# Attention stage of a fused layer: half of the probability transposes moved from TensorE to the transfer engines, with Q, rope and output banks rearranged

## What was changed

For units 36 to 117 the first row's probabilities are transposed by `dma_start_transpose` on the SyncE queue, one transfer for each row, from SBUF to SBUF; TensorE transposes the second row only, in batches of eight 128 by 128 tiles instead of batches of four tile pairs, always in bank ptb[0]. From unit 64 on these batches stand in slots 2 and 4 (and 1, where there is a third), and ScalarE copies all of them out, VectorE none. The copied tiles land in every second 128 columns. A(V) waits for both the copies and the transfer. For heads 32 to 58 the Q projection is spread over four slots instead of two, and squaring, root mean square and rope come later. Outputs 2 to 14 and 31 to 39 use bank ps[7] of their own, with the waits that kept them and the queries apart left out.

```diff
...
     s_ptr = sem("p_batches_transposed")
+    s_pdma = [sem("first_rows%d_transposed_by_dma" % i) for i in range(4)]
     s_pev = [sem("p_batches_evicted_by_scalar"), sem("p_batches_evicted_by_vector")]
...
     def pt_of(v):
-        w = row_len(v, 1) * 2 - 128
+        w = row_len(v, 1) * 2 - (0 if by_dma(v) else 128)
         if v < 32:
...
         return v - 3 if v % 32 >= 4 else 0
+    def by_dma(v):
+        return 36 <= v < 118
+    def rows_by_dma(v):
+        return s_pdma[v % 4], 16 * ((v - 36) // 4 + 1)
     def batches(v):
-        return (row_len(v, 1) // 128 + 3) // 4
+        nt = row_len(v, 1) // 128
+        return (nt + 7) // 8 if by_dma(v) else (nt + 3) // 4
     first_batch = [0]
...
     def by_vector(v, b):
-        return v >= 64 and b == 1
+        return v >= 64 and b == 1 and not by_dma(v)
+    def spread(n):
+        return 32 <= n < 59
+    def batch_in(u, k):
+        v, b = u - 2, k
+        if v < 0:
+            return None
+        if u >= 64 and by_dma(v):
+            b = (k - 1) // 2 if k % 2 else batches(v)
+        return b if b < batches(v) else None
+    def pt_bank(v, b):
+        return ptb[0] if by_dma(v) else ptb[(first_batch[v] + b) % 2]
     evicted = [(0, 0)]
...
         pt = pt_of(v)
+        if by_dma(v):
+            x, y = b * 8, min(b * 8 + 8, row_len(v, 1) // 128)
+            to = pt.rearrange("p (t x) -> p t x", x=256)[:, x:y, 128:256]
+            return to, pt_bank(v, b)[:, 0:(y - x) * 128].rearrange("p (t x) -> p t x", x=128)
         x, y = b * 1024, min(b * 1024 + 1024, row_len(v, 1) * 2 - 128)
-        return pt[:, x:y], ptb[(first_batch[v] + b) % 2][:, 0:y - x]
+        return pt[:, x:y], pt_bank(v, b)[:, 0:y - x]
     def stat(u, i, n=1, step=1):
...
         return 15 <= o < 31
+    def own_bank(o):
+        return 2 <= o < 15 or 31 <= o < 40
     def o_bank(o):
         if beside_scores(o):
             return ps[3]
+        if own_bank(o):
+            return ps[7]
         if o < 46:
...
         e.wait_ge(s_rev, 18)
-        for n in range(NN):
+        def pair_rows(n):
             h = n % H
...
                                 ar[at:at + 32, o:o + 512]).then_inc(s_zd[h % 2], 16)
+        def transpose_row(v):
+            m, p = row_len(v, 0) // 128, p_at(v, 0)
+            e.wait_ge(s_av, pt_freed(v))
+            e.wait_ge(s_scl, 2 * v + 1)
+            e.dma_start_transpose(pt_of(v).rearrange("p (t x) -> p t x", x=256)[:, 0:m, 0:128],
+                                  p_in(v)[:, p:p + m * 128]).then_inc(s_pdma[v % 4], 16)
+        pair_rows(0)
+        for n in range(NN):
+            if by_dma(2 * n - 2):
+                transpose_row(2 * n - 2)
+            if n + 1 < NN:
+                pair_rows(n + 1)
+            if by_dma(2 * n - 1):
+                transpose_row(2 * n - 1)
         def init(p, k):
...
                 if not two:
-                    if (pr, k) == (1, 0) and n + 2 < NN:
+                    if (pr, k) == (0, 0) and spread(n - 1):
+                        finish_q(n + 1)
+                    if (pr, k) == (1, 0) and n + 2 < NN and not spread(n):
                         sine_q(n + 2)
                     if k in (1, 2):
                         scale_row(u - 1, k - 1)
-                    if (pr, k) == (1, 2) and n + 2 < NN:
+                    if (pr, k) == (1, 2) and spread(n):
+                        cosine_q(n + 2)
+                    elif (pr, k) == (1, 2) and n + 2 < NN:
                         finish_q(n + 2)
-                if k == 1 and u >= 66:
+                if k == 1 and u >= 66 and by_vector(u - 2, 1):
                     evict_p(u - 2, 1)
                 if k == 3:
                     e.wait_ge(s_max, pc)
                     tiny(e.tensor_tensor(stat(u, 8, 2), stat(u, 0, 2, 2), stat(u, 1, 2, 2), ALU.min))
                     e.tensor_tensor(pairs(stat(u, 10, 4)), both(stat(u, 8, 2)), pairs(stat(u, 0, 4)),
                                     ALU.subtract).then_inc(s_d, 1)
-                    if pr == 0 and n + 2 < NN:
+                    if pr == 1 and spread(n):
+                        sine_q(n + 2)
+                    if pr == 0 and n + 2 < NN and not spread(n):
                         cosine_q(n + 2)
...
                 e.wait_ge(s_ptr, first_batch[p_freed(u) + 1])
+                if by_dma(p_freed(u)):
+                    e.wait_ge(*rows_by_dma(p_freed(u)))
             elif u in (34, 35):
...
                 two = len(cut) == 2
-                evicts = u >= 2 and k < batches(u - 2) and not by_vector(u - 2, k)
+                batch = batch_in(u, k)
+                evicts = batch is not None and not by_vector(u - 2, batch)
                 if two and (pr, k) == (1, 0) and n + 2 < NN:
                     rms_q(n + 2)
                 if k == 0:
                     wait_for_p(u)
-                if (two or u >= 96) and evicts:
-                    evict_p(u - 2, k)
+                if (two or u >= 66) and evicts:
+                    evict_p(u - 2, batch)
                 e.wait_ge(s_max, pc + 1)
...
                     e.activation(stat(u, 14, 4), stat(u, 10, 4), AF.Exp).then_inc(s_pw, 1)
-                if not two and u < 96 and evicts:
-                    evict_p(u - 2, k)
-                if (pr, k) == (0, 3) and n + 2 < NN:
+                if not two and u < 66 and evicts:
+                    evict_p(u - 2, batch)
+                if not two and n + 2 < NN and (pr, k) == ((1, 2) if spread(n) else (0, 3)):
                     rms_q(n + 2)
-                if pr == 0 and n + 2 < NN and k == len(cut) // 2 - 1:
+                if pr == 0 and n + 2 < NN and k == (3 if spread(n) else len(cut) // 2 - 1):
                     square_q(n + 2)
...
                     e.wait_ge(s_qln, n)
-                if o_of(n - 3) is not None and not beside_scores(o_of(n - 3)):
+                if o_of(n - 3) is not None and not beside_scores(o_of(n - 3)) and not own_bank(o_of(n - 3)):
                     e.wait_ge(s_y1ev, o_of(n - 3) + 1)
...
                     e.wait_ge(s_exp, first_piece[64])
-                if not beside_scores(o):
+                if not beside_scores(o) and not own_bank(o):
                     e.wait_ge(s_qln, min(o + (20 if o < 32 else 22), NN))
...
                 wait_evicted(e, first_batch[v + 1])
+                if by_dma(v):
+                    e.wait_ge(*rows_by_dma(v))
                 if v:
                     e.wait_ge(s_aT, v)
             for tt in range(lo, hi):
                 x = 0 if tt < nt - 1 else 128
+                at = tt * 256 + (x if by_dma(v) else 0)
                 mm = e.matmul(ps[4][:, x:256], ar[:, V_O + tt * 512 + g * 128:V_O + tt * 512 + (g + 1) * 128],
-                              pt_of(v)[:, tt * 256:(tt + 1) * 256 - x], start=(tt == 0), stop=(tt == nt - 1))
+                              pt_of(v)[:, at:at + 256 - x], start=(tt == 0), stop=(tt == nt - 1))
             if part == parts - 1:
...
                 e.wait_ge(s_scl, 2 * v + 2)
-            if B > 1:
+            if by_dma(v):
+                wait_evicted(e, B)
+                for i, tt in enumerate(range(8 * b, min(8 * b + 8, nt))):
+                    p = p_at(v, 1) + tt * 128
+                    mm = e.transpose(ptb[0][:, i * 128:(i + 1) * 128], p_in(v)[:, p:p + 128], identS[:, :])
+                mm.then_inc(s_ptr, 1)
+                return
+            if v > 0 and by_dma(v - 1):
+                wait_evicted(e, B)
+                e.wait_ge(s_y1ev, 40)
+            elif B > 1:
                 wait_evicted(e, B - 1)
             o = 0
             for tt in range(4 * b, min(4 * b + 4, nt)):
                 for r in range(2):
                     if r == 1 or tt < nt - 1:
                         p = p_at(v, r) + tt * 128
-                        mm = e.transpose(ptb[B % 2][:, o:o + 128], p_in(v)[:, p:p + 128], identS[:, :])
+                        mm = e.transpose(pt_bank(v, b)[:, o:o + 128], p_in(v)[:, p:p + 128], identS[:, :])
                         o += 128
...
                 pc += 1
-                if u >= 2 and k < batches(u - 2):
-                    transpose_p(u - 2, k)
+                if batch_in(u, k) is not None:
+                    transpose_p(u - 2, batch_in(u, k))
                 if u >= LAG and (k % 2 == 0 if half == 2 else k == 1):
                     attend(u - LAG, k // 2, half)
-                if pr == 0 and n + 2 < NN and k < half:
+                if pr == 0 and spread(n):
+                    query(n + 2, 4 * k, 4 * k + 4)
+                elif pr == 0 and n + 2 < NN and k < half:
                     query(n + 2, 16 * k // half, 16 * (k + 1) // half)
                 if n < NT - 4 and (pr, k) in ((0, 1), (1, 0)):
                     value(n + 4, 8 * pr, 8 * pr + 8)
                 if NT - 4 <= n < NT and (pr, k) in ((0, 1), (1, 0)):
                     late_r(24 * (n - NT + 4) + 12 * pr)
-                if n + 2 < NN and (pr, k) == (0, half):
```

(1 more changed line is left out.)

## What the kernel has to compute

```python
xn = layernorm(x)                                  # (8, 2048, 2048)
q, k, v = heads of xn @ Wq.T, xn @ Wk.T, xn @ Wv.T # 16 query heads, 4 K/V heads, D = 128
q, k = rope(rms_norm(q)), rope(rms_norm(k))
bias = Rq @ Rk.T per head, 12 heads, rank 32, scaled (4 of them symmetrised); 4 heads without
attn = softmax(causal(q @ k.T / sqrt(128) + bias)) # 2048 x 2048 per head
a = (attn @ v) @ Wo.T
f = gelu(fp16(xn) @ W0.T + b0) @ W1.T + b1         # 2048 -> 8192 -> 2048
return x + a + f
```

## The kernel as it stood

| | |
|---|---|
| time, median of 3 | 2835.74 us |
| profiled execution | 2830.72 us, span 2829.2 us on the slowest core |
| cores' spans | 2817.2 to 2829.2 us, granted clock 0.997 to 0.999 |
| PE / DVE / ACT / POOL busy | 96% / 70% / 38% / 24% |
| chain that ended last | PE 86%, DVE 4%, issue 3%, DMA 3%, ACT 3% |
| 430 to 1180 us (750 us) | PE 703.76, DVE 566.40, ACT 546.21 us busy; DMA share 0.41 |

### Profiler output for the unedited kernel

How to read it: one execution, slowest core, us unless ns; L and a number is a source line. 1 busy time by engine, 2 the same in 40 slices (tenths; PEclk the granted TensorE clock), 3 DMA queues, 4 the chain that set the end, 5 groups by cost and what they waited for, 6 DMA issues and landing times.

```text
span 2829.2 us, 48955 instructions; the slowest of 8 cores (2817.2 to 2829.2 us)
## 1 busy us (share of the span) xinstructions
PE 2715.9 (96%) x15152; PEld 1361.9 (48%) x15152; DVE 1988.9 (70%) x3402; ACT 1073.9 (38%) x2090; POOL 681.0 (24%) x972
## 2 busy tenths in 40 slices
PE   4999999999998999899999999999999999999999
PEld 2445555555555555544444444444444444444444
DVE  5645566677787777628977677677778776776776
ACT  4546666777777777622112012021021020120210
POOL 1001112123322222322530320311325403203113
PEclk9999999999999999999999999999999999999999
DMA  9553545543342232667854444446998644444457
GB/s 201 137 129 53 95 78 89 98 80 72 70 76 46 50 58 52 114 128 163 172 101 85 82 88 90 90 90 139 174 171 173 127 85 87 90 90 90 86 107 151
DMA packets 97737, 293.81 MB, mean 104 GB/s; under 512 B 13264, under 2 KB 24528, under 8 KB 94672
## 3 DMA queue, kind: packets, MB, share of 16 engines
q0 software_dynamic: 63552, 222.33, 45.2%
q1 hardware_dynamic: 32352, 68.17, 8.6%
q10 hardware_dynamic: 1584, 0.18, 0.0%
HBM read 474.14 MB, written 29.36 MB: 178 GB/s over the span
## 4 chain that ended last, share of the span: by engine, by line
PE 86%; DVE 4%; issue 3%; DMA 3%; ACT 3%; DVEq 0%; POOL 0%; ACTq 0%; POOLq 0%; SPq 0%
PE sc L1347 26%; PE ps L1347 26%; PE ps L1153 8%; PE ps L1242 5%; PE sc L1265 4%; PE ps L1303 3%; PE ps L1286 3%; PE sc L1173 3%; PE sc L1272 3%; PE sc L1242 2%; PE sc L1198 2%; DVE statS L769 2%; DMA ar<-x 1%; DMA xnT<-w 1%; PE sc L1215 1%
## 5 line engine op out<-in xcount | busy, mean ns | idle before, releaser
L1347 PE MATMUL sc<-ar,xnT 128*128 128x512 f16 (+1 forms) x2560 | 566.1, 380 | 4.2 <-DVE xnT L823 2.3
L1347 PE MATMUL ps<-ar,xnT 128*128 128x512 f16 (+1 forms) x2560 | 563.0, 379 | 0.0
L769 DVE TENSOR_REDUCE statS<-sc 128x1 f32<-128x1024 f32 (+7 forms) x384 | 349.8, 911 | 241.5 <-PE sc L1272 185.2
L835 DVE TENSOR_TENSOR xnT<-xnT 128x1024 bf16<-128x1024 bf16 x640 | 491.7, 769 | 7.5 <-DMA xnT<-w 7.5
L1347 PEld LDWEIGHTS sc<-ar,xnT 128*128 128x128 bf16 x2560 | 250.3, 98 | 309.7 <-issue 11.0
L1347 PEld LDWEIGHTS ps<-ar,xnT 128*128 128x128 bf16 x2560 | 250.5, 98 | 302.0
L1446 POOL DMA_DIRECT2D xnT<-w x256 | 138.5, 544 | 689.7 <-PE sc L1347 354.0
L1153 PE MATMUL ps<-xnT,ar 128*128 128x512 f16 x1024 | 237.9, 381 | 10.2 <-ACT tmp L1018 10.2
L1265 PE MATMUL sc<-ar 128*128 128x512 bf16 (+3 forms) x640 | 211.9, 347 | 34.4 <-ACT ar L1071 24.1
L1071 ACT ACTIVATE ar<-sc,statS 128x768 bf16<-128x768 f32 (+7 forms) x256 | 206.5, 807 | 94.0 <-DVE statS L769 93.5
L1347 PE MATMUL ps<-xnT 128*128 128x512 f16 x1024 | 228.2, 381 | 2.9 <-DVE tmp L859 2.2
(11 more groups left out here) (137 smaller groups left out, 3701.5 us busy)
## 6 DMA issues: line engine op xcount, KB each, us to landing
xnT<-w POOLq DMA_DIRECT2D x256, 512.0 KB, 6.9
ar<-wq POOLq DMA_DIRECT2D x64, 512.0 KB, 5.4
ar<-wo POOLq DMA_DIRECT2D x62, 512.0 KB, 5.2
ar<-x SPq DMA_DIRECT2D x16, 1024.0 KB, 8.1
ar<-xT SPq DMA_DIRECT2D x48, 256.0 KB, 8.2
outT<-ar SPq DMA_DIRECT2D x48, 256.0 KB, 5.8
y1sp<-tmp POOLq DMA_DIRECT2D x64, 128.0 KB, 5.3
ex<-y1sp SPq DMA_DIRECT2D x64, 128.0 KB, 8.2
```

The costliest lines, as they stand in the source:

```text
L769: e.tensor_reduce(stat(u, 2 * r + (a > 0)), scb[pc % 2][:, 0:b - a], axis=AX.X, op=ALU.max, negate=True).then_inc(s_max, 1)
L835: e.tensor_tensor(wsum(i), wblk(U, x), wblk(U, y), op).then_inc(s_ws, 1)
L1347: mm = e.matmul(corner(U, bank), left[:, k * 128:(k + 1) * 128], x, start=(k == 0 and not adds), stop=(k == 7), skip_group_check=adds)
```

## Forecast, written ahead of the run

The prediction took TensorE to bound the attention stage: 2833 us, less 44 for the moved transposes, less 5 for the spread Q and separate bank, plus 5 for late transfers, about 2789 us, range 2764 to 2850.

## Timing with the edit

Run time went down by 1.4%.

The changed kernel took 2797.72 us (median of 4 runs, 2792.51 to 2798.83) against 2835.76 us before (lowest 2830.31). The ratio is 0.9862, 95% interval 0.9847 to 0.9878: 38 us less by the medians, within 2%, and 9 us above the 2789 us forecast. One of the runs before took 3123.61 us; such slow runs, in which one half of the chip's cores shows a lower granted clock, are left out of every ratio.

The account below looks back on a forecast made before the run.

Parts of the forecast that it names:

- The moved transposes: Attention, first rows of units 36 to 117: 796 tiles at 55 ns each taken off TensorE, 44 us less.
- the step that names TensorE as the limit: Attention stage: TensorE bounds it, busy for 704 of 750 us, while the other engines have room.
- they should keep up with a faster TensorE: Score loop: feeders VectorE and ScalarE, relieved of copies worth 35 and 26 us, should keep pace with TensorE.
- 5 us for the bank and Q: Attention: Q work over four slots and the separate output bank save a few waits, 5 us gained.
- the term of the banks: Attention: the separate output bank's part in the 5 us gain counted together with the spread Q work.
- The 5 us set against the gain: A(V) in the attention: waits now and then on late transfers, 5 us lost.
- The danger that did not come: A(V), last 22 units: transfers at 1 us a tile cost 88 us, total 2877 us; slower by over 2%: 0.13.

## Afterwards

### Why the prediction came out where it did

The forecast was 2789 us, 44 us under a starting point of 2833 us; the measurement was 2797.72 us, 38 us under the 2835.76 us of the kernel before. (The forecast's start was 3 us low.) The total holds, in part by luck. Call the time from TensorE's first to its last score matmul, median of the cores, the stretch: it fell by 41.5 us. The moved transposes with their fewer copies, and nothing else, sized at 44 us, gave 15.9 of them, and the separate banks and the spread Q on top, sized with the copies at 5 us, gave 25.6: one term was 28 us too large as it stood, the other 21 us too small, and the change happened to bring both.

**The main cause.** TensorE bounds the attention, 796 transposes of 128 by 128 were taken from its stream, and outputs 2 to 14 and 31 to 39 got a bank apart from Q, without which most of the time set free would have gone into waits. At 55 ns each, by the timeline of the kernel before, the transposes are 44 us. With these transposes put back on TensorE and all else as changed, the kernel took about as long as before (ratio 1.0008, interval 0.9971 to 1.0046), and the stretch, 972.4 us before and 930.9 us after, went back to 962.2 us. So the step that names TensorE as the limit was right. Its size was right within limits: the 31.3 us that came back are 39 ns a transpose, nearer to the 55 ns taken than to the listed 220 ns, by which 796 transposes would be 175 us.

**What failed: "they should keep up with a faster TensorE", with 5 us for the bank and Q.** The prediction took the separate output bank and the spread Q for a small bonus. With the transposes moved alone, the stretch shortened by 15.9 us, not by 44. Q, its sum of squares and the output block share one PSUM bank, and each waits for ScalarE to empty it. Q's wait for the output's copy (L1153 for L1018 before) grew from 10.2 to 22.8 us once TensorE had less between the two. Giving outputs 2 to 14 and 31 to 39 a bank of their own on top, with Q still in two slots, shortened the stretch by 27.7 us, to 928.8 us. So the term of the banks was sized at under 5 us and measures 28. With outputs 2 to 14 alone back in the shared bank, 11.7 us of the stretch were lost. The two parts don't add up independently: with the transposes back on TensorE, the banks, the spread Q and the fewer copies together are worth 10 us (972.4 to 962.2). The transposes and the banks each need the other.

That a bank used in turn is the limit fits the Trainium skill's page "Perfetto Trace Analysis", section "Optimizing Tensor Performance", Matmuls: independent groups of matmuls should rotate through different PSUM banks, so that one's emptying overlaps the next one's matmuls. This case agrees with it, by the 27.7 us.

**What failed: the place of the new wait.** The 5 us set against the gain were for A(V), the products of probabilities and V, waiting on late transfers. Without transfers the kernel's stretch is 3.4 us shorter (927.5 us), so 5 us was about the right bound; but six of the eight cores list no wait for a transfer at all, one 1.0 us and one 11.0 us. And A(V) did wait, 32 us in 26 waits, for another thing: ScalarE's copy of the second batch of tiles. That batch is transposed in slot 4, the last of a unit, and A(V) of the next unit wants it right after the first score piece, while ScalarE has an exponential and Q's root mean square ahead of the copy. One such wait on core 0 of the changed kernel (start, length, line, count, idle before): the exponential, the two instructions of the root mean square (L1064, L1069), the copy of the A(V) before (L1077), the copy of the batch (L1107), and then A(V):

```profile
707.98 1.11 ACT L1141 ACTIVATE xnT<-sc,statS 128x1024 bf16<-128x1024 f32 x1 [1.95 <-DVE statS L830]
...
709.08 0.77 ACT L1064 ACTIVATE tmp<-ps,cstS 128x512 f32<-128x512 f32 x1
710.00 0.72 ACT L1069 ACTIVATE tmp<-tmp,cstS 128x512 f32<-128x512 f32 x1
710.62 0.36 ACT L1077 ACTIVATE ar<-ps 128x256 bf16<-128x256 f32 x1
710.89 0.37 ACT L1107 ACTIVATE xnT<-ps 128x256 f32<-128x256 f32 x1
```

```profile
711.62 0.82 PE L1359 MATMUL ps<-xnT,ar 128*128 128x256 bf16 x6 [1.48 <-ACT xnT L1107]
```

The root mean square stands there because of the spread Q: with Q back in two slots A(V) waited for this copy only 1.0 us. The prediction didn't ask how much time is left from slot 4 to the reader, nor what else ScalarE is given in that time. With the batches in slots 1 and 3 the wait is gone and the kernel is faster still: ratio 0.9809, stretch 910.4 us. So the change left 20.5 us in the stretch unused.

**What was worth nothing: the spread Q.** Put back into two slots, with squares and rope at their old places, it leaves the time where it is (0.9856 against 0.9862, 928.8 against 930.9 us). Whether it is worth something with the batches in slots 1 and 3 was not tried. It halves the scores' waits for exponentials, 29.9 to 13.5 us, and A(V) gets them back as 32 us for the copy.

**The danger that did not come.** Slower transfers, at 1 us a tile, would have made 2877 us. Rows landed in 4.0 us (median, core 0; longest 6.6 us), where about 12 us, a unit and a half by the prediction's estimate of 8.5 us a unit, were to be had. On the other cores the medians were 3.8 to 4.1 us and the longest 6.5 to 11.1 us, but 22.3 us on core 6.

Left open: 10 us of the stretch remained with TensorE's load restored; whether they come from the banks, the spread Q, or 54 fewer copies on VectorE and 50 on ScalarE was not separated.

### What to carry to other kernels

Work taken from the engine that bounds a stage turns into time only if the waits around it don't grow: look for PSUM banks with several users in turn, since their waits lengthen as the work between them shrinks, and count a bank of their own as part of the gain. When a batch moves to a later slot, count the time from its slot to its reader, with the queue of the engine that copies it. A listed wait that a rearrangement removes may only have moved, so compare the stage's length, not the wait.

### What the runs showed of the hardware

The tiles of one DMA transpose overlap. On core 0 (SyncE's time for the issue, ns min/median/max, then first and last start; the last line is the time from issue to landing):

```profile
L615 SPq DMA_TRANSPOSE xnT<-ar x55: 1200/1317/2593, 412.0 to 1046.5; - x55
L615 SPq DMA_TRANSPOSE xnT<-xnT x27: 1262/1382/2922, 596.3 to 1058.3; - x27
...
DMA to landing us min/median/max: 3.2/4.0/6.6
```

The Trainium skill's page "VectorE: DVE Perf Modes", section "The three transpose paths", gives 1309 ns for one 128 by 128 bf16 transpose by DMA; as an estimate from it, a row of 15 tiles one after another would take 19.6 us. No row took more than 6.6 us on this core, so tiles of one transfer overlap, and the measurement decides.

Where the transfer engines were full, rows took far longer. Between 430 and 475 us, core 6 of the changed kernel had its transfer engines fully busy (shares of 0.98 to 1.41 in the four stretches of 10 us from 430 to 470 us, with rows and 512 KB weight loads together), and six rows took 8.9 to 22.3 us to land. On core 0, where the engines' share in these 45 us was 0.88, seven rows took 5.1 us (median). What set core 6 apart the trace doesn't show. TensorE's timeline on core 6 at that time (start, length, line, count, idle before):

```profile
447.00 0.98 PE L1359 MATMUL ps<-xnT,ar 128*128 128x256 bf16 x8 [0.40 <-DMA xnT<-ar]
...
462.17 0.98 PE L1359 MATMUL ps<-xnT,ar 128*128 128x256 bf16 x8 [2.65 <-DMA xnT<-ar]
...
473.52 1.33 PE L1359 MATMUL ps<-xnT,ar 128*128 128x256 bf16 x6 [7.97 <-DMA xnT<-ar]
...
474.64 5.27 PE L1312 MATMUL ps<-ar 128*128 128x512 bf16 x16
```

The granted clock was full (2.4 GHz) before the 8 us wait, 0.50 of it (the level of 1.2 GHz) from 468 us, within the wait, to 476 us, 0.51 from 476 to 478 us and full again from 478 us on, and the 16 output matmuls took 5.27 us where they take 3.62 elsewhere. All in all this core's stretch is 947.3 us, 16.4 us longer than the median. The same kernel's other seven cores list no such wait over 1 us; of the other kernels with transfers, the one with the batches in slots 1 and 3 had one core that waited 3.9 us for a row, the one with Q in two slots two cores (3.4 and 3.9 us), and the one whose TensorE transposes the first rows too one core (3.3 us). Core 6 ended only 2 us after the next slowest (2795.7 against 2793.7 us).
